# A layer of token mixing, state space and experts: the expert stage in steps of two groups

**Profile.** How to read it: one execution, slowest core, us unless ns; L and a number is a source line. 1 busy time by engine, 2 the same in 40 slices (tenths; PEclk the granted TensorE clock), 3 DMA queues, 4 the chain that set the end, 5 groups by cost and what they waited for, 6 DMA issues and landing times.

```text
span 258.2 us, 4757 instructions
## 1 busy us (share of the span) xinstructions
PE 233.8 (91%) x1645; PEld 137.3 (53%) x1645; DVE 161.0 (62%) x282; ACT 122.2 (47%) x286; POOL 103.8 (40%) x123
## 2 busy tenths in 40 slices
PE   8999999999799997875698889999999999878993
PEld 7643233324333432224363366888888888546661
DVE  0265267596889779993989987742233248644644
ACT  2222235917486485408362567445556554341441
POOL 5000000000100010477803878067777777787750
PEclk9999999999999999999689999999999999997999
DMA  5999992000000590002389214457877634413211
GB/s 144 332 388 386 283 205 55 0 0 3 3 0 5 118 212 3 10 20 86 111 194 205 60 48 130 124 132 181 214 173 165 128 74 103 106 26 69 45 26 41
DMA packets 46375, 29.74 MB, mean 115 GB/s; under 512 B 33073, under 2 KB 41457, under 8 KB 45841
## 3 DMA queue, kind: packets, MB, share of 16 engines
q1 hardware_dynamic: 30608, 23.15, 35.0%
q10 hardware_dynamic: 12672, 3.15, 5.5%
q0 software_dynamic: 3072, 3.15, 5.2%
HBM read 20.46 MB, written 8.98 MB: 114 GB/s over the span
## 4 chain that ended last, share of the span: by engine, by line
PE 57%; DVE 17%; issue 9%; ACT 7%; POOL 4%; DMA 3%; POOLq 0%; DVEq 0%; ACTq 0%
PE ring L958 10%; PE turn L977 9%; PE acc L809 8%; PE ring L795 7%; POOL back_v L566 4%; PE ring L1006 4%; PE side L838 3%; DVE mixed L1138 3%; PE side L923 2%; PE acc L1019 2%; PE ring L752 2%; DVE dg L1288 2%; ACT squares L610 2%; PE side L768 2%; DVE state L1182 2%
## 5 line engine op out<-in xcount | busy, mean ns | idle before, releaser
L556 POOL DMA_INDIRECT slots<-n,slot_i x48 | 49.1, 1024 | 42.9 <-DVE slot_i L1248 29.1
L1275 DVE TENSOR_TENSOR act<-ring,silu 128x512 f32<-128x512 f32 x56 | 38.3, 688 | 43.1 <-ACT silu L675 42.7
L566 POOL DMA_INDIRECT back_v<-results,slot_i x48 | 46.7, 972 | 14.6 <-issue 13.4
L675 ACT ACTIVATE silu<-ring 128x512 f32<-128x512 f32 x56 | 33.3, 596 | 37.2 <-PE ring L1006 32.5
L1138 DVE TENSOR_TENSOR mixed<-ring,dg 128x1024 f32<-128x1024 f32 x32 | 38.3, 1217 | 8.7 <-PE ring L795 8.7
L546 POOL TENSOR_TENSOR n<-n,stats 128x512 f32<-128x512 f32 x4 | 4.2, 1050 | 86.7 <-DVE stats L1156 86.6
L809 PE MATMUL acc<-mixed,v 128*64 128x512 f32 x128 | 33.4, 613 | 0.1
L795 PE MATMUL ring<-kq 64*128 64x512 f32 x128 | 32.3, 612 | 0.0
L1006 PE MATMUL ring<-nT,w_sb 64*128 64x256 f32 x128 | 22.6, 432 | 9.5 <-DVE dg L1288 6.0
L977 PE MATMUL turn<-w_sb,act 128*128 128x64 f32 (+1 forms) x192 | 26.5, 281 | 0.0
L977 PEld LDWEIGHTS turn<-w_sb,act 128*128 128x128 f32 x192 | 23.2, 191 | 3.2 <-issue 0.7
(11 more groups left out here) (160 smaller groups left out, 320.8 us busy)
## 6 DMA issues: line engine op xcount, KB each, us to landing
dg<-dgT SPq DMA_DIRECT2D x8, 512.0 KB, 8.0
dg<-given SPq DMA_DIRECT2D x8, 512.0 KB, 7.5
slots<-zeros SPq DMA_DIRECT2D x3, 1024.0 KB, 13.2
w_shared<-w SPq DMA_DIRECT2D x48, 64.0 KB, 2.1
slots<-slots SPq DMA_DIRECT2D x24, 128.0 KB, 2.9
results<-res ACTq DMA_DIRECT2D x24, 128.0 KB
w_sb<-w SPq DMA_DIRECT2D x2, 1024.0 KB, 14.4
xs<-xT SPq DMA_DIRECT2D x4, 256.0 KB, 7.0
```

The lines of the kernel that those rows point to most:

```text
L556: pool.indirect_dma_start(out=slots_dram[r], out_offset=bass.IndirectOffsetOnAxis(ap=slot_i[:, r, k, i:i + 1], axis=0), in_=n2[:, u % 2, i ...
L566: pool.indirect_dma_start(out=back_v[:, r, i, k, :], out_offset=None, in_=results_dram[r], in_offset=bass.IndirectOffsetOnAxis(ap=slot_i[: ...
L675: s.activation(silu[:, n % 2], hidden_banks(n)[:, :, 0:PAIRS * P], ACT.Silu).then_inc(silu_done, 1)
L1275: dve.tensor_tensor(act[:, n % ACT_BUFS], hidden_banks(n)[:, :, PAIRS * P:2 * PAIRS * P], silu[:, n % 2], ALU.mult).then_inc(act_done, 1)
```

**Starting point.**

| what | before |
|---|---|
| time, median of 3 runs (lowest to highest) | 259.99 us (259.56 to 260.14) |
| the profiled execution, time / span | 259.96 us / 258.2 us |
| granted TensorE clock, mean | 0.979 |
| TensorE busy | 233.8 us (91%) x1645 |
| VectorE busy | 161.0 us (62%) x282 |
| ScalarE busy | 122.2 us (47%) x286 |
| GpSimd busy | 103.8 us (40%) x123 |
| GpSimd busy in 165 to 170 us / 170 to 175 us / 245 to 258.2 us | 1.01 (x2) / 3.83 (x4) / 3.77 (x4) us |
| one VectorE product of 128x512 f32 (L1275), mean | 688 ns |

**Task.**

```python
def reference(x, ...):                       # x: (4, 1, 1024, 64) float32
    # token mixing
    q, k, v = x @ Wq + bq, x @ Wk + bk, x @ Wv + bv
    scores = jnp.einsum('btd,bsd->bts', q, k)
    y = jnp.einsum('bts,bsd->btd', d_gamma * scores, v) @ Wo + bo
    h = jnp.where(y >= 0, y, prelu_a * y)
    # state space
    n = layernorm(h)
    Bm, C = jnp.split(n @ Wbc + bbc, 2, axis=-1)
    A_bar = jnp.exp(-softplus(n @ Wd + bd))
    s = associative_scan(A_bar, (1.0 - A_bar) * Bm * (n @ Wx + bx))   # s[t] = A_bar[t] s[t-1] + u[t]
    h = h + (C * s) @ Wy + by
    # 16 experts, the two best of each token
    n = layernorm(h)
    probs, idx = top_k(softmax(n @ gate_w + gate_b), 2)               # normed to a sum of 1
    hidden = silu(n @ w1[e]) * (n @ w2[e])                            # 64 -> 128, for each expert e
    return h + sum over the two experts of probs * (hidden @ w3[e])
```

**Patch.** Two neighbouring groups of the list form a pair, and an iteration handles a pair: the first products of both groups, then the results of both groups of the pair before, then the turning of the rows of the pair after the next. Rows are loaded, turned and copied, and results copied and stored, for two groups by one instruction or DMA each. The list now has 14 dense groups ahead of the routed ones, 2 between the second and the third routed unit, and 16 behind (before: 12, 0, 20). The scaling of the rows of the second norm moves from GpSimd to VectorE. The first four products by the routing weights have beats of their own, and the table of beats, the rates, the places of the combining steps and of the weight loads are set anew. The diff, without the parts that only pass new loop bounds on:

```diff
--- before.py
+++ after.py
...
@@ -67,16 +68,16 @@
 BEAT = {
-    "relu": (1, 1), "sq1": (4, 4), "std1": (4, 4), "tanh_table": (0, 10), "turned": (6, 6), "tanh": (11, 8),
-    "keep": (12, 8), "half": (22, 22), "sqrt_table": (11, 15), "sq2": (18, 17), "std2": (19, 17), "h": (21, 18),
-    "center1": (3, 1), "turn": (6, 7), "d": (7, 7), "x": (8, 8), "b": (10, 10), "c": (12, 12), "out": (15, 14),
-    "center2": (16, 16), "turn_h": (21, 17), "count": (24, 22), "owner_row": (31, 23), "prelu": (1, 0),
-    "var1": (3, 0), "scale1": (5, 0), "xs": (9, 8), "bx": (13, 10), "scan0": (13, 12), "scan1": (13, 13),
-    "read": (13, 13), "residual": (14, 14), "var2": (19, 17), "scale2": (19, 17), "logits": (19, 17),
-    "mark0": (21, 17), "one0": (21, 17), "mark1": (23, 19), "one1": (23, 21), "place": (24, 22), "slots": (25, 23),
-    "spread": (29, 23), "owners": (32, 27), "weights": (24, 36), "dispatch": (25, 0), "x_turn": (23, 2),
-    "x_taken": (27, 2), "given_turn0": (26, 2), "given_taken0": (28, 4), "given_turn1": (28, 2),
-    "given_taken1": (29, 2),
+    "relu": (1, 0), "sq1": (2, 2), "std1": (3, 3), "tanh_table": (0, 4), "turned": (4, 5), "tanh": (9, 8),
+    "keep": (9, 10), "half": (23, 25), "sqrt_table": (11, 11), "sq2": (18, 14), "std2": (18, 14), "h": (22, 21),
+    "center1": (2, 0), "turn": (5, 5), "d": (6, 6), "x": (8, 8), "b": (10, 9), "c": (13, 9), "out": (15, 12),
+    "center2": (16, 14), "turn_h": (19, 15), "count": (24, 21), "owner_row": (31, 28), "prelu": (0, 0),
+    "var1": (0, 2), "scale1": (4, 4), "xs": (9, 7), "bx": (13, 8), "scan0": (13, 8), "scan1": (13, 9),
+    "read": (13, 9), "residual": (14, 11), "var2": (17, 15), "scale2": (18, 16), "logits": (18, 16),
+    "mark0": (20, 18), "one0": (22, 18), "mark1": (22, 19), "one1": (22, 19), "place": (23, 22), "slots": (24, 22),
+    "spread": (28, 28), "owners": (32, 29), "weights": (23, 28), "dispatch": (23, 0), "x_turn": (24, 8),
+    "x_taken": (29, 1), "given_turn0": (27, 2), "given_taken0": (31, 5), "given_turn1": (29, 4),
+    "given_taken1": (31, 2),
 }
@@ -88,25 +89,27 @@
 GATE_W_BEAT = 12
-SLOT_BUFS = 4
+SLOT_BUFS = 2
 ACT_BUFS = 4
-RES_LAG = 3
-WEIGHTS_AFTER = (-1, -1, -1, -1, 3, 3, 5, 7, 9, 10, 11, 15)
+WEIGHTS_AFTER = (-1, -1, -1, -1, 2, 2, 2, 3, 5, 6, 7, 8)
 FFN_BEAT = 66
-FFN_RATES = (2, 2, 0, 1, 2, 2, 5, 3, 4, 4, 1, 5, 4, 2, 5, 3, 2, 3, 5, 4, 3, 5, 4, 2)
-POOL_ORDER = ("n0", "n1", "s1", "n2", "s2", "n3", "s3", "g1", "g2", "g3")
+FFN_RATES = (1, 2, 1, 2, 1, 2, 1, 2, 1, 2, 1, 2, 1, 2, 1, 3, 1, 2, 3, 1, 2, 2, 0, 0)
+POOL_ORDER = ("s1", "s2", "s3", "g1", "g2", "g3")
 PIECES = 4
 WEIGHT_BUFS = 8
-RES_BUFS = 4
+RES_BUFS = 2
 GIVEN_LOADS = 4
-DENSE_RUNS = (12, 0, 0, 20)
-FIRST_TURN = 23
+DENSE_RUNS = (14, 0, 2, 16)
+WEIGH_BEATS = (60, 61, 62, 63)
+FIRST_TURN = 22
@@ -122,7 +125,7 @@
 DENSE_POS = [ITEMS.index(("dense", k)) for k in range(DENSE)]
-COMBINE_AFTER = (35, 37, 39, 43, 49, 58)
+COMBINE_AFTER = (17, 21, 22, 23, 28, 29)
 WARM = 50
@@ -157,21 +160,17 @@
-def result_iteration(p):
-    kind, k = ITEMS[p]
-    return p + RES_LAG + (kind == "dense" and k % 2 == 0)
-def results_at(n):
-    return [p for p in range(ALL_GROUPS) if result_iteration(p) == n]
-END_AT = tuple(result_iteration(DENSE_POS[(c + 1) * NE - 1]) for c in range(2))
+def routed_pair(i):
+    kind, g = ITEMS[2 * i] if 0 <= i < ALL_PAIRS else ("", 0)
+    return g // 2 if kind == "routed" else None
+END_AT = tuple(DENSE_POS[(c + 1) * NE - 1] // 2 + 1 for c in range(2))
 TURN_AT = (max(END_AT[0] + 1, FIRST_TURN), END_AT[1])
...
@@ -273,11 +272,11 @@
-        slots = sb("slots", [P, SLOT_BUFS, GB, D])
-        slots_t = sb("slots_t", [P, 2, PAIRS, P])
+        slots = sb("slots", [P, SLOT_BUFS, 2 * GB, D])
+        slots_t = sb("slots_t", [P, 2, 2 * PAIRS, P])
         silu = sb("silu", [P, 2, 2, PAIRS * P])
         act = sb("act", [P, ACT_BUFS, 2, PAIRS * P])
-        res = sb("res", [P, RES_BUFS, GB, D])
+        res = sb("res", [P, RES_BUFS, 2 * GB, D])
         back_v = sb("back_v", [P, PARTS, UT, 2, D])
...
@@ -356,13 +355,11 @@
-        def result_bank(n):
-            return turn[:, 0:GB * D]
         sum_bank = acc[:, 0:CW // 2]
-        slots_bank = side[:, 0, 0:PAIRS * P]
+        slots_bank = side[:, 0, :]
+        result_bank = turn[:, :]
@@ -450,15 +447,15 @@
-            def load_slots(n):
-                r, g = part_and_group(n)
+            def load_slots(i):
+                r, g = part_and_group(2 * i)
                 if g == 0:
                     sp.wait_ge(scattered[r], 16 * 2 * UT)
-                if n >= SLOT_BUFS:
-                    sp.wait_ge(sturned, n - SLOT_BUFS + 1)
-                sp.dma_start(slots[:, n % SLOT_BUFS, :, :],
-                             slots_dram[r][g * GB * P:(g + 1) * GB * P, :]
-                             .rearrange("(n p) c -> p n c", p=P)).then_inc(ld_slots[n % SLOT_BUFS], 16)
+                if i >= SLOT_BUFS:
+                    sp.wait_ge(sturned, i - SLOT_BUFS + 1)
+                sp.dma_start(slots[:, i % SLOT_BUFS, :, :],
+                             slots_dram[r][g * GB * P:(g + 2) * GB * P, :]
+                             .rearrange("(n p) c -> p n c", p=P)).then_inc(ld_slots[i % SLOT_BUFS], 16)
...
@@ -540,12 +537,6 @@
-            def scale_rows(u):
-                pool.wait_ge(raw_taken, u + 1)
-                pool.wait_ge(scale_done, u + 1)
-                pool.tensor_tensor(n2[:, u % 2], n2[:, u % 2], stats[:, 1, 2, :].unsqueeze(2).broadcast_to([P, UT, D]),
-                                   ALU.mult).then_inc(norm_done[1], 1)
@@ -560,7 +551,7 @@
                 for i in range(RES_BUFS):
-                    pool.wait_ge(stored[i], 16 * ((r + 1) * GROUPS // RES_BUFS))
+                    pool.wait_ge(stored[i], 16 * ((r + 1) * GROUPS // 2 // RES_BUFS))
                 for i in range(UT):
@@ -570,9 +561,7 @@
                 u = int(name[1])
-                if name[0] == "n":
-                    scale_rows(u)
-                elif name[0] == "s":
+                if name[0] == "s":
                     scatter(u)
@@ -662,11 +651,11 @@
-            def take_slots(n):
-                s.wait_ge(sturned, n + 1)
-                if n >= 2:
-                    s.wait_ge(hid_done, ROUTED_POS[n - 2] + 1)
-                s.activation(slots_t[:, n % 2].rearrange("p n c -> p (n c)"), slots_bank, ACT.Copy).then_inc(sin_done, 1)
+            def take_slots(i):
+                s.wait_ge(sturned, i + 1)
+                if i >= 2:
+                    s.wait_ge(hid_done, ROUTED_POS[2 * (i - 2) + 1] + 1)
+                s.activation(slots_t[:, i % 2].rearrange("p n c -> p (n c)"), slots_bank, ACT.Copy).then_inc(sin_done, 1)
@@ -674,27 +663,26 @@
-            def take_result(n):
-                s.wait_ge(res_done, ROUTED_POS[n] + 1)
-                if n >= RES_BUFS:
-                    s.wait_ge(stored[n % RES_BUFS], 16 * (n // RES_BUFS))
-                s.activation(res[:, n % RES_BUFS].rearrange("p n d -> p (n d)"), result_bank(n), ACT.Copy).then_inc(res_read, 1)
-                r, g = part_and_group(n)
-                s.wait_ge(res_read, n + 1)
-                s.dma_start(results_dram[r][g * GB * P:(g + 1) * GB * P, :]
-                            .rearrange("(n p) d -> p n d", p=P), res[:, n % RES_BUFS]).then_inc(stored[n % RES_BUFS], 16)
-            def expert_piece(n, piece):
-                if piece == 0 and n < ALL_GROUPS and ITEMS[n][0] == "routed":
-                    take_slots(ITEMS[n][1])
-                if piece == 2 and 1 <= n <= ALL_GROUPS:
-                    silus(n - 1)
+            def take_result(i):
+                s.wait_ge(res_done, ROUTED_POS[2 * i + 1] + 1)
+                if i >= RES_BUFS:
+                    s.wait_ge(stored[i % RES_BUFS], 16 * (i // RES_BUFS))
+                s.activation(res[:, i % RES_BUFS].rearrange("p n d -> p (n d)"), result_bank, ACT.Copy).then_inc(res_read, 1)
+                r, g = part_and_group(2 * i)
+                s.wait_ge(res_read, i + 1)
+                s.dma_start(results_dram[r][g * GB * P:(g + 2) * GB * P, :]
+                            .rearrange("(n p) d -> p n d", p=P), res[:, i % RES_BUFS]).then_inc(stored[i % RES_BUFS], 16)
+            def expert_piece(i, piece):
+                if piece == 0 and routed_pair(i + 1) is not None:
+                    take_slots(routed_pair(i + 1))
+                if piece in (1, 2) and i < ALL_PAIRS:
+                    silus(2 * i + piece - 1)
                 if piece == 3:
-                    for p in results_at(n):
-                        if ITEMS[p][0] == "routed":
-                            take_result(ITEMS[p][1])
-                if piece == 3 and n in END_AT:
-                    take_sum(END_AT.index(n))
+                    if routed_pair(i - 1) is not None:
+                        take_result(routed_pair(i - 1))
+                    if i in END_AT:
+                        take_sum(END_AT.index(i))
...
@@ -913,15 +901,15 @@
-            def turn_slots(n):
```

(96 more changed lines are left out.)

**Effect.** Change in run time: +1.6%.

| what | before | after |
|---|---|---|
| time, median (lowest to highest) | 259.89 us (259.06 to 262.32) | 264.29 us (262.4 to 266.62) |
| ratio to before, 95% interval | 1 | 1.0156 (1.0118 to 1.0194) |
| the profiled execution, time / span | 259.96 / 258.2 us | 266.83 / 265.1 us |
| granted TensorE clock, mean | 0.979 | 0.957 |
| TensorE busy | 233.8 us (91%) | 230.5 us (87%) |

The changed kernel is slower by 4.4 us between the medians. Its profiled execution is one of its slower ones, 2.5 us above the median, and the ratio, which leaves such executions out, makes the loss 4.1 us.

What follows compares the result with a forecast made beforehand. The prediction took TensorE and GpSimd's 81.3 us queue as the bounds, with the last slots' arrival decisive. Terms -1.8 - 1.0 + 0.7, about -2.1, and about 1 us more from the tail gave 256.9 us, range 252.5 to 260.5.

Steps and rivals of the forecast that it cites:

- GpSimd's queue sets the end: Tail of the kernel: the last unit's scatters and gathers keep their 81.3 us, so little of TensorE's saving reaches the end.
- a routed pair saves 0.3 to 0.6 us: TensorE, routed groups: pairing saves switches, an estimated 0.3 to 0.6 us per pair, 4 to 7 us over twelve.
- the term of -2.8 us: TensorE ahead of the last slots: two routed groups become dense, -1.8 us; pairing there, -1.0 us; slots come earlier.
- one queue of 81.3 us without a gap: GpSimd, once the last unit's slots are known: 16 scatters and 48 gathers follow one another, 81.3 us.
- The term of about 1 us for fewer waits in the tail: Tail of the kernel: fewer waits were estimated to save about 1 us more.
- priced at +0.7 us: Four row scalings move from GpSimd to VectorE, some 0.7 us each; only the last counts in the last slots' chain.
- The forecast's own rival: VectorE, full mid-kernel: four scalings (2.8 us) and reordered beats delay the last slots 2 us; 262 us; slower's chance 0.21.

**Why the prediction was wrong.**

The change was forecast to win 3 us and lost 4.4 (264.29 against 259.89 us, ratio 1.0156, 1.0118 to 1.0194).

**The main cause.** The end of the changed kernel follows GpSimd's queue: 16 scatters of the last unit and 48 gathers, about 1.25 us each. In its trace and in those of five variants of it the end comes 9.0 to 9.3 us behind the start of the last gather (9.2 us in the kernel before). The change makes that queue start late and gives it a gap. With only the first four products by the routing weights moved back behind the last mixing, the kernel took 262.63 us (ratio 1.0083). With only the weight loads of the shared blocks spread to one set of four behind each pair, it took 262.19 us (1.008). With both it took 261.34 us (1.0035, 1.0008 to 1.0062). So the two account for 0.0121 of the 0.0156, by the ratios 3.1 of 4.1 us (4.4 between the medians).

**First cause: work ahead of the last unit.** In the changed kernel four products of 0.68 us (0.60 from the start of one to that of the next step) stand on VectorE between the last mixings, at 109.55, 111.56, 117.11 and 119.50 us. VectorE is nearly full there (busy 12.78 of 14.40 us from 108.2 us on), and the last unit's state space, norm, routing and slots all follow those mixings. The step behind the last mixing stood at 121.87 us instead of 117.79, the first scatter of the last unit at 173.79 instead of 168.69. With the four products behind the mixing these were 118.47 and 169.49 us. Not all of that distance is theirs: in the profiled execution of the changed kernel 1.8 us of the 4.1 were there before the first product, at the slots of the first routed unit (107.13 against 105.31 us). By the times the products cost 1.9 us with the second cause in place and 1.2 us without it (1.008 against 1.0035).

**Second cause: one queue for rows and weights.** A step of two groups needs its rows as one load, and SyncE issues it in order with the weight loads, 0.6 to 0.8 us each. Twelve weight loads (9.42 us) stood ahead of the rows of the fourth pair. TensorE waited 2.31 us for them, and the first products behind the wait took 3.55 us instead of 2.06. The results of the first routed unit came late, and GpSimd stood idle for 2.62 us between the scatters and the gathers. That this stop is the cause shows in two orders of the weight loads with the last unit's first scatter at 172 us in both. With two sets of four behind each of the fourth and the fifth pair, TensorE stood for 2.02 us, the unit's last results were copied at 191.01 us, GpSimd waited 3.44 us and the kernel took 265.53 us. With one set behind each pair there was no stop, the copy came at 186.22 us, GpSimd did not wait and the kernel took 262.19 us. In groups of one, with four row buffers, the results landed in step with the last scatter: the first gather began 0.31 us behind it, released by a result. Before had next to no slack there that a later result could use up.

Point by point:

- That GpSimd's queue sets the end, and that little of what TensorE saves reaches it, was right. TensorE was done at 254.7 us of the changed kernel's 265.1. With both edits it was done at 250.0 us, 4.7 us earlier than in the kernel before, and the kernel still took 0.9 us longer.
- That a routed pair saves 0.3 to 0.6 us was right, at the lower end: 4.36 us instead of 4.70, 0.34. Over twelve pairs that is 4.1 us on an engine that isn't last.
- The step that failed is the term of -2.8 us, that the last unit's slots come earlier because the groups ahead of them cost TensorE less (1.8 us for two groups that became dense, 1.0 for the pairing). The slots hang on the end of the mixing, where four products on VectorE delay them, and behind it the cheaper groups gave them nothing: from the step behind the last mixing to the slots it is 49.9 us before, 51.0 in the changed kernel and 50.1 to 50.4 with either or both of the two edits. The slots came 5.1 us later in the profiled execution (172.83 against 167.73 us) and 3.4 us later with one set of weight loads behind each pair (171.11). The four products that moved ahead of the last mixing were in the diff and were given no price.
- The second step that failed is that scatters and gathers stay one queue of 81.3 us without a gap. The order of the weight loads was in the diff too and was not followed to the results; nor were the row buffers, two of double size instead of four, which no run tried alone.
- The term of about 1 us for fewer waits in the tail is shown by no run: the end comes 9.2 us behind the start of the last gather before and 9.1 us in the changed kernel.
- The row scaling on VectorE was priced at +0.7 us and costs nothing: alone in the kernel before it gave 259.97 us, ratio 0.9991 (0.9974 to 1.0009), and taken back out of the changed kernel 265.22 us (1.0176, 1.0113 to 1.024). Alone in the kernel before, two scalings of 0.69 us ahead of the last mixing left the step behind it where it was, at 117.87 us instead of 117.79.
- The forecast's own rival, 262 us because scalings and reordered beats on a full VectorE make the last slots late and GpSimd's queue carries that to the end, named the first road rightly. It had a chance of 0.21, put part of the delay on the scalings, which cost nothing, and did not see the second road.

**What stays open.** 0.9 us (0.0035). In the kernel with both edits the scatters of the last unit still begin at 170.68 us, 2.0 us later than before, so it arises ahead of them. 1.3 us of this are there at the slots of the first routed unit (106.62 against 105.31 us): VectorE waits 1.46 us for TensorE where it made a step of the mixing before. This points to the new order of beats, which no run put back. A share of TensorE's clock is not excluded: the mean granted clock was still 0.965 against 0.979.

**What to carry to other kernels.**

Find the queue that ends last and ask of each line of a diff only two things: does it move the start of that queue, and does it open a gap in it; time saved on another engine is not a gain until one of these answers says so. Work that is moved to an earlier place has a price even where it costs the same, if the engine is full there and the last chain passes through it. Larger steps need their inputs in larger lumps: look at what shares the issuing queue with those lumps, and spread it to one lot a step.

**What the runs showed of the hardware.**

A wait of about 2 us on TensorE was followed by a lower clock and cost 1.6 to 2.1 times its length. In the kernel with only the four products by the weights moved back it stood idle for 2.02 us before the rows of the fourth pair came; from 172.2 to 179.5 us the granted clock was 0.57, 32 first products took 3.78 us instead of 2.06 and 16 results 2.62 instead of 2.00. Wait and slower work together are 2.0 + 1.7 + 0.6 = 4.3 us. With one set of weight loads behind each pair the rows came in time, and the clock was 1.00 from 168.8 to 185 us. In the changed kernel itself the wait was 2.31 us and only the first products behind it were slow: 2.3 + 1.5 = 3.8 us.

The Trainium skill, "TensorE: Matmul & The Clock Gate", Part 1: The HAM clock gate, gives the array two clocks, 1.2 GHz when it was idle and 2.4 GHz when it was busy. The trace agrees: the slowest first products take 3.78 / 2.06 = 1.8 times as long as those at a granted clock of 1.00, so most of them ran at the lower of the two.

A load of SyncE with an address from a register holds its queue for about 0.65 us (0.47 us of issuing and the gap to the next), so a queue passes hardly seven of them in the 4.36 us of a routed pair.
